# A bound on the indices of every indirect gather in a two-layer graph kernel

### Which function is being tuned?

```python
# layer 0, twice
h_i, h_j = h[ei], h[ej]                       # ei = src, ej = dst
edge_input = jnp.concatenate([h_i, h_j, edge_attr], axis=-1)
m_ij = jax.nn.relu(edge_input @ We1 + be1) @ We2 + be2
h = h + jax.ops.segment_sum(m_ij, ej, num_segments=N)
# then x = layernorm(x + h + bias)
# layer 1, once
norm = dinv[src] * ew * dinv[dst]
h = x @ weight.T
out = jax.ops.segment_sum(h[src] * norm[:, None], dst, num_segments=n)
# then x = layernorm(x + relu(out + bias) + x)
```

### Which lines change?

The helper through which all indirect gathers go, 1750 of them in one execution, gets two more arguments. `bounds_check` gives the highest index that is carried out; `oob_is_err=False` means that a row whose index is above it is left out silently, with no error raised. `NPAD - 1` is 3327, the last row of each table. No index of the inputs is above it.

```diff
             def rows(out_, table, index):
                 return pool.indirect_dma_start(out=out_, out_offset=None, in_=table,
-                                               in_offset=bass.IndirectOffsetOnAxis(ap=index, axis=0))
+                                               in_offset=bass.IndirectOffsetOnAxis(ap=index, axis=0),
+                                               bounds_check=NPAD - 1, oob_is_err=False)
```

### What does the profiler show before the change?

The page is one execution under the profiler, slowest core; times in us unless marked ns, Lnnn a source line. Parts: engine busy times, 40 slices in busy tenths (PEclk is TensorE's granted clock), DMA queues, the critical chain, the costliest instruction groups (busy, mean ns, idle before and its releaser), DMA issues.

```text
span 2415.2 us, 50508 instructions
## 1 busy us (share of the span) xinstructions
PE 2206.5 (91%) x15282; PEld 1709.7 (71%) x15282; DVE 1396.0 (58%) x3830; ACT 895.9 (37%) x1461; POOL 1702.9 (71%) x1772
## 2 busy tenths in 40 slices
PE   2899999999999999899999999999999779999996
PEld 2677666667767666666666666666666579999995
DVE  2765565655555552655555555555453467777875
ACT  2443434444333442334444334444343332322322
POOL 3677777777777776377777777777777377767763
PEclk8999999999999999899999999999999889999998
DMA  5333333333333333333333333333333212112111
GB/s 143 90 104 101 102 102 102 103 99 101 102 100 102 103 101 94 111 93 102 100 100 101 100 102 102 102 99 99 100 102 101 66 47 52 50 49 51 48 47 49
DMA packets 156160, 218.70 MB, mean 91 GB/s; under 512 B 73955, under 2 KB 107609, under 8 KB 155950
## 3 DMA queue, kind: packets, MB, share of 16 engines
q0 software_dynamic: 56272, 115.27, 18.7%
q1 hardware_dynamic: 92638, 98.41, 14.5%
q10 hardware_dynamic: 7168, 4.09, 0.7%
HBM read 207.48 MB, written 10.12 MB: 90 GB/s over the span
## 4 chain that ended last, share of the span: by engine, by line
POOL 45%; issue 30%; PE 17%; DMA 3%; DVE 3%; ACT 1%; POOLq 1%; SPq 0%; DVEq 0%; ACTq 0%
POOL gat L524 45%; PE ps L728 6%; PE ps L719 6%; PE ps L595 3%; DMA gat<-dst_row 1%; DMA gat<-p_dram,idx 1%; DMA gat<-z_dram,idx 1%; DMA cbase_dram<-cint 0%; PE ps L634 0%; PE ps L658 0%; PE ps L584 0%; PE ps L618 0%; PE ps L802 0%; DVE node_a L1216 0%; DVE msg L1235 0%
## 5 line engine op out<-in xcount | busy, mean ns | idle before, releaser
L524 POOL DMA_INDIRECT gat<-p_dram,idx x1422 | 1366.6, 961 | 470.4 <-issue 430.8
L658 PE MATMUL ps<-node_a,x 128*128 128x512 bf16 x2400 | 727.8, 385 | 0.0
L1235 DVE TENSOR_TENSOR msg<-ps,gat 128x512 f32<-128x512 f32 (+1 forms) x404 | 252.8, 627 | 683.9 <-DMA gat<-p_dram,idx 592.3
L1216 DVE TENSOR_SCALAR node_a<-ps,row_id 128x512 bf16<-128x512 f16 x1200 | 486.6, 474 | 45.1 <-PE ps L641 36.0
L595 PE MATMUL ps<-hot,msg 128*128 128x64 f32 x3232 | 425.4, 278 | 81.8 <-ACT msg L920 78.2
L595 PEld LDWEIGHTS ps<-hot,msg 128*128 128x128 f32 x3232 | 389.3, 192 | 108.3 <-ACT msg L920 96.8
L658 PE MATMUL ps<-node_a,adj 128*128 128x512 bf16 x1200 | 461.1, 384 | 0.0
L584 PEld LDWEIGHTS ps<-rhs,lhs 96*128 96x128 f32 x3232 | 397.6, 194 | 52.8 <-ACT lhs L901 23.1
L524 POOL DMA_INDIRECT gat<-z_dram,idx x328 | 322.2, 982 | 155.6 <-issue 99.4
L584 PE MATMUL ps<-rhs,lhs 96*128 96x128 f32 x3232 | 400.8, 278 | 24.1 <-ACT lhs L901 16.6
L658 PEld LDWEIGHTS ps<-node_a,x 128*128 128x128 bf16 x2400 | 238.1, 103 | 247.0 <-issue 15.4
(11 more groups left out here) (158 smaller groups left out, 1859.1 us busy)
## 6 DMA issues: line engine op xcount, KB each, us to landing
dbc<-dst_row SPq DMA_DIRECT2D x202, 256.0 KB
lhs<-eaT SPq DMA_DIRECT2D x202, 128.0 KB
gat<-p_dram,idx POOLq DMA_INDIRECT x1422
rhs<-q_dram SPq DMA_DIRECT2D x202, 32.0 KB
gat<-z_dram,idx POOLq DMA_INDIRECT x328
idx<-src_g SPq DMA_DIRECT2D x243, 4.0 KB
p_dram<-node_a ACTq DMA_DIRECT2D x12, 256.0 KB
q_dram<-node_b SPq DMA_DIRECT2D x12, 256.0 KB, 3.6
```

Of the source, the lines that this page charges most:

```text
L524: return pool.indirect_dma_start(out=out_, out_offset=None, in_=table, in_offset=bass.IndirectOffsetOnAxis(ap=index, axis=0))
L658: mm = nc.tensor.matmul(ps_own, p_part[k][:, t, :], shot[j % 2][:, t - t0, :, :].rearrange("p j e -> p (j e)"), start=(t == 0 and k == 0), ...
L1216: last = V.tensor_scalar(shot[j % 2][:, t - t0, :, :].rearrange("p j e -> p (j e)"), ps_ids, row_id[:, t:t + 1], None, ALU.is_equal)
L1235: V.tensor_tensor(msg[s][:, c0:c1, :], ps_pre(s, h)[:, 0:(c1 - c0) * P].rearrange("p (c f) -> p c f", f=P), gat[s][:, c0:c1, :], ALU.add). ...
```

### What were the times without the change?

| what | value |
|---|---|
| median of three executions | 2410.26 us (2410.15 to 2415.21) |
| the profiled execution's own time | 2415.21 us |
| its span | 2415.2 us |
| TensorE (PE) busy | 2206.5 us, 91% |
| VectorE (DVE) busy | 1396.0 us, 58% |
| ScalarE (ACT) busy | 895.9 us, 37% |
| GpSimd (POOL) busy | 1702.9 us, 71% |

### What happened to the run time?

Slower: a run takes 4.7% more time than it did.

The changed kernel takes 2530.2 us at the median (2526.69 to 2530.58, 4 runs); the kernel before, measured beside it, takes 2412.74 us (2410.15 to 2415.22, 4 runs). The ratio is 1.047, with a 95% interval from 1.0451 to 1.0489. The spans of the two profiled executions, 2415.2 and 2528.4 us, differ by 113.2 us, and that is what the traces can explain.

The account below looks back on a forecast made before the run. The prediction took GpSimd's stream of gathers to bound both message passes; 67 us there plus 8 us in the third pass, added to 2410 us, gave 2485 us, range 2404 to 2650 us.

Parts of the forecast that it names:

- the side that was given the larger chance: Whole kernel: slower by over 0.2%, chance 0.52, against 0.40 for within 0.2% and 0.08 for faster by over 0.2%.
- GpSimd's stream sets the end of the message passes: Both message passes: 1422 gathers fill nearly the whole stretch; each nanosecond a gather gains costs about 1.4 us.
- Handing over the bound is hidden: GpSimd's sequencer: passing the bound overlaps the running gather, so the next gather starts on time; no cost added.
- The descriptor work grows by 5%, 47 ns: Each 128-row gather of 961 ns, 7.5 ns a row: a comparison per row adds an estimated 5%, 47 ns.
- The sum was 75 us: Whole kernel: 67 us from 1422 message-pass gathers plus 8 us from the third pass's 328, at 47 ns each.
- Half of what the third pass's gathers gain counts: Third pass, 328 gathers: about 56 us are slack, so half of their gain counts, 8 us.

### Why was the prediction right, and what it missed?

The prediction was 2485 us, and the measured time is 2530.2 us, inside the range of 2404 to 2650 us and on the side that was given the larger chance. The main cause of the slower time is that a gather which names a bound takes GpSimd 52 ns longer to write up, 997 instead of 945 ns at the median, in a kernel whose two message passes are each one unbroken stream of 711 gathers. That alone is 74 us of the 113 us between the traces.

**GpSimd's stream sets the end of the message passes.** This held. The work of its gathers there grew by 106.9 us and the two passes together by 98.3 us. The gathers and the gaps between them fill the passes: 748.9 + 222.6 us make the 971.6 us of the second. VectorE's wait for gathered rows grew from 588 to 687 us in the same time.

**Handing over the bound is hidden.** This held. Each gather got a register write of 29 ns ahead of it, on GpSimd's sequencer, and the gap between gathers stayed 0.30 us. With the writes alone and no bound the kernel took 2434.96 us beside 2434.92 us; with the bound in a register written once the gather kept its 997 ns and the kernel was 5.1% slower than before.

**The descriptor work grows by 5%, 47 ns.** The step held in its kind: each gather that names a bound takes longer. That the size came near the measured 52 ns is luck, as the picture under it was wrong. It charged 7.5 ns to each row and took a share of that. Gathers of fewer rows show that a gather isn't paid by the row: 0.96 us for 128 rows, 0.89 us for 32. The bound added about 60, 38, 41 and 25 ns at 128, 96, 64 and 32 rows, so only a part of it goes with the rows. It is the bound as such that costs: with an error in place of the silent skip the median was 1010 ns.

**The sum was 75 us.** This is the term that was mis-sized, and what it lacked is a second cost: it took a gather's duration to grow by the same for all. In the message passes 33 us of the 106.9 are gathers that became long, more than 50 ns over the median, and 31 us of these met VectorE's one-hot comparison: it started 45 ns or more ahead of them, and they took up to 0.5 us more. In the second pass 25 of 101 comparisons stood so before the change and 80 after it, and long gathers rose from 28 to 86. With VectorE held back in that pass by a clear of 0.27 us ahead of the comparison they fell to 32, while the first pass, without a clear, had 48 where it had 43; the slowdown, there on another chip, was 4.0% in place of 4.7%. With the bound the comparison's median lead over the gather grew by 0.08 us in this pass, and by 0.10 us between two kernels on another chip, of which one names a bound. That this shift comes from the longer pitch, about two times 52 ns between the gather that VectorE waited for and the one it then meets, is argued and not tested by itself. Nor is the size of this second cost the bound's alone: a kernel without a bound had 71 long gathers in its second pass on another chip, where the trace before the change has 28. Between kernels with and without a bound the time of the long gathers over the median grew by 44 us there, against 33 us here.

**Half of what the third pass's gathers gain counts.** The prediction gave 8 us. Their work grew by 21.2 us and the pass by 13.3 us, so six tenths counted, of a larger gain.

The Trainium skill has a rule on this meeting, in "SBUF — State Buffer", section "Who interferes with whom": a VectorE instruction with two inputs in SBUF contends with a GpSimd instruction that reads SBUF, for a pair of ports that is an exclusive lock, and the order of issue decides who is blocked. The traces agree where the comparison leads: 0.10 us ahead, it made the gather take 1.47 us instead of 1.00, and the gather went on only near the comparison's end, 0.55 to 0.58 us after its start. In the other direction they show a lock of a moment and not of the whole gather: a comparison that started 0.04 us ahead left the gather at 1.00 us and itself took 0.77 us instead of 0.69, and comparisons that started 0.07 us or more behind a gather's start kept their 0.69 us.

The lower granted clock of TensorE, 0.961 in the mean before and 0.941 after, lies near the upper of its two levels (2.4 GHz) in both. It goes with a TensorE that waits more (122.4 us for ScalarE's messages after, 75.4 us before); no experiment here separates it. It is not what paces the message passes, as the gathers and their gaps of 0.30 us fill them. In the second pass its clock is 0.94 of full speed after, against 0.96, and its products are busy 31 us longer there for the same work (874.9 against 843.6 us).

The long gathers that remained with the clear are explained by the clear: in 28 of the 32 it started 0.06 to 0.34 us ahead of the gather, with the comparison right behind it. Still open are how the 52 ns divide between a fixed step and the rows, and why the comparison stands differently against the gathers from chip to chip.

### What carries over to other kernels?

Where GpSimd's indirect gathers follow each other without a pause, what an option adds to a gather is paid once per gather at full price (52 ns each here): count the gathers on the chain, multiply, and leave out a bound on indices that are known to be good. A VectorE instruction with two inputs in SBUF that starts a tenth of a microsecond ahead of a gather can cost it half a microsecond, so after every change of the gather's length look at the long gathers and not only at the median. A register write ahead of each gather cost nothing here (2434.96 us with 1750 of them, 2434.92 us without).

### What did the runs show of the hardware?

- An indirect gather's time on GpSimd hardly depends on its rows: 0.96, 0.93, 0.91 and 0.89 us for 128, 96, 64 and 32 rows of 512 B.
- A bound costs a gather of 128 rows 52 ns when indices over it are skipped and 65 ns when they are errors (945, 997 and 1010 ns at the median), though no index is over it. With fewer rows it costs less, but not in proportion: 38, 41 and 25 ns at 96, 64 and 32 rows.
- The delay from a meeting turns on a few nanoseconds: in the second pass after the change, a comparison that started 44 ns ahead of a gather added nothing to it, one that started 45 ahead added 515 ns. In the first pass of the same kernel the border lay between 32 and 36 ns. Further ahead it adds less, 0.23 us from 0.33 us ahead, as lead and delay add up to 0.55 to 0.58 us.
- Adding a VectorE instruction of 0.27 us per group in one pass made the kernel without the bound 0.4% faster (ratio 0.996, 0.9943 to 0.9977), as it moved the comparison off the gathers' starts.
